# Attention: the next batch's first key and query products each one head later, none at the place behind the input transposes

### What does this kernel compute?

```python
qkv = rmsnorm(x, norm1_w) @ qkv_w + qkv_b
q, k, v = split(qkv)                       # 16 heads of 32 columns
q_prime, k_prime = relu(q), relu(k)
# causal sums over the keys, weighted by cos(pi/2 * (l - l') / L)
context = q_cos @ cumsum(k_cos v) + q_sin @ cumsum(k_sin v)
norm    = q_cos @ cumsum(k_cos)   + q_sin @ cumsum(k_sin)
output  = context / (norm + EPS)
h = x + output @ out_w + out_b
```

### Which lines change?

The four entries of `plan` for the next batch's chunks move from heads 11 to 14 to heads 12 to 15. Head 11 has no entry now, head 15 has one. All engines follow the same table. The orders among these pieces and the banks they use stay the same, and so does SyncE's list of copies.

```diff
     plan = {1: [("y", 0)], 2: [("y", 1)], 3: [("k", 2)], 4: [("q", 2)], 5: [("y", 2)], 6: [("y", 3)], 7: [("k", 3)], 8: [("q", 3)],
-            9: [("x", 0), ("x", 1)], 10: [("x", 2), ("x", 3)], 11: [("k", 4)], 12: [("q", 4)], 13: [("k", 5)], 14: [("q", 5)]}
+            9: [("x", 0), ("x", 1)], 10: [("x", 2), ("x", 3)], 12: [("k", 4)], 13: [("q", 4)], 14: [("k", 5)], 15: [("q", 5)]}
+
```

### What does the profiler show before the change?

How to read it: one execution, slowest core, us unless ns; L and a number is a source line. 1 busy time by engine, 2 the same in 40 slices (tenths; PEclk the granted TensorE clock), 3 DMA queues, 4 the chain that set the end, 5 groups by cost and what they waited for, 6 DMA issues and landing times. The chain is left out here.

```text
span 3355.7 us, 45344 instructions
## 1 busy us (share of the span) xinstructions
PE 2943.0 (88%) x14112; PEld 2379.8 (71%) x14112; DVE 1900.6 (57%) x3160; ACT 1625.4 (48%) x2874; POOL 1408.1 (42%) x1087
## 2 busy tenths in 40 slices
PE   6888889887799999999499999839898898888984
PEld 5777777776588888887388888727676677667763
DVE  4566665565422222112466666538778777787784
ACT  5666666665321111111244554437656656566562
POOL 3677676676243323333144444300423433334232
PEclk9999999998899999999799999969999999999997
DMA  4333333332411100010347677575443444344432
GB/s 131 90 87 106 98 107 84 87 90 77 142 51 38 37 25 25 25 37 26 126 127 211 175 203 196 152 185 134 116 126 102 127 128 114 113 120 114 121 104 64
DMA packets 224760, 354.15 MB, mean 106 GB/s; under 512 B 28057, under 2 KB 96161, under 8 KB 224690
## 3 DMA queue, kind: packets, MB, share of 16 engines
q1 hardware_dynamic: 224690, 353.26, 37.1%
HBM read 193.77 MB, written 109.07 MB: 90 GB/s over the span
## 5 line engine op out<-in xcount | busy, mean ns | idle before, releaser
L460 POOL TENSOR_TENSOR a_pT_l<-a_pT,a_pT_h 128x512 fp32r<-128x512 f32 (+1 forms) x384 | 418.8, 1121 | 200.7 <-ACT a_pT_h L555 200.6
L1990 ACT ACTIVATE c_pT_h<-c_ps 128x512 fp32r<-128x512 f32 x512 | 303.5, 596 | 250.2 <-PE c_ps L2165 234.6
L2051 DVE TENSOR_TENSOR c_pT_l<-c_ps,c_pT_h 128x512 fp32r<-128x512 f32 x512 | 339.2, 682 | 80.7 <-ACT c_pT_h L1990 79.3
L1005 ACT ACTIVATE m_g_f<-m_bank,m_b 128x512 f32<-128x512 f32 x128 | 88.0, 688 | 572.5 <-PE m_bank L134 572.5
L1055 DVE CAST m_g_h<-m_g_f 128x512 fp32r<-128x512 f32 x128 | 71.1, 560 | 498.8 <-ACT m_g_f L1005 498.8
L2045 DVE TENSOR_REDUCE c_nmax<-c_ps 128x1 f32<-128x1024 f32 x260 | 315.5, 1214 | 56.5 <-PE c_ps L2158 56.5
L949 POOL TENSOR_TENSOR m_g_l<-m_g_f,m_g_h 128x512 fp32r<-128x512 f32 x128 | 167.8, 1313 | 396.6 <-DVE m_g_h L1055 396.6
L2165 PE MATMUL c_ps<-c_ident,c_pr 128*128 128x128 f32 x2048 | 315.7, 278 | 12.4 <-DVE c_oT L2063 8.9
L2165 PEld LDWEIGHTS c_ps<-c_ident,c_pr 128*128 128x128 f32 x2048 | 258.6, 144 | 83.0 <-issue 11.5
L1980 ACT ACTIVATE c_pr<-c_ps,c_nmax 128x1024 f32<-128x1024 f32 x260 | 289.5, 1114 | 56.1 <-DVE c_nmax L2045 54.4
L2174 PE MATMUL c_ps<-c_pT_l,c_VS 128*128 128x512 f32 x512 | 234.7, 458 | 92.9 <-DVE c_pT_l L2051 75.5
(11 more groups left out here) (244 smaller groups left out, 7363.0 us busy)
## 6 DMA issues: line engine op xcount, KB each, us to landing
c_KS<-k_halves SPq DMA_DIRECT2D x67, 512.0 KB
c_VS<-v_halves SPq DMA_DIRECT2D x66, 512.0 KB, 5.0
v_halves<-p_V SPq DMA_DIRECT2D x16, 2048.0 KB, 6.9
c_QS<-q_halves SPq DMA_DIRECT2D x67, 256.0 KB
c_KM<-k_halves SPq DMA_DIRECT2D x67, 256.0 KB
a_QS<-a_q_h SPq DMA_DIRECT2D x256, 64.0 KB, 2.0
a_KS<-a_k_h SPq DMA_DIRECT2D x256, 64.0 KB, 2.0
k_halves<-p_kT_h SPq DMA_DIRECT2D x32, 512.0 KB, 7.9
```

The costliest lines, as they stand in the source:

```text
L460: pool.tensor_tensor(pT_l[:, m % 2, piece(j)], pT[:, m % 2, piece(j)], pT_h[:, m % 2, piece(j)].bitcast(F32), ALU.subtract).then_inc(pl_re ...
L1990: act.activation(pT_h[:, (m * KT + k) % RING, :], bank[bank_of(n)], ACT.Copy).then_inc(ph_ready, 1)
L2051: dve.tensor_tensor(pT_l[:, slot, :], bank[bank_of(n)], pT_h[:, slot, :].bitcast(F32), ALU.subtract)\
```

### How long did it take before?

| what | value |
|---|---|
| time, median of 3 runs | 3347.75 us (3347.5 to 3353.09) |
| profiled execution, its own time | 3357.51 us, span 3355.7 us |
| TensorE busy | 2943.0 us, 88% of the span |
| VectorE, ScalarE, GpSimd busy | 57%, 48%, 42% |
| 338 to 438 us (about one turn): TensorE busy | 88.76 us of 100 |
| same stretch: GpSimd, ScalarE, VectorE busy | 68.67, 64.39, 61.23 us |

### Did it help?

Faster: a run takes 0.69% less time than it did.

The changed kernel takes 3327.9 us, median of 7 runs (3321.54 to 3334.34), against 3347.75 us (3347.05 to 3353.09) before: ratio 0.9931, 95% interval 0.9917 to 0.9945. That is 0.7% faster, 20 us.

The account below looks back on a forecast made before the run. Taking TensorE to set the pace of a steady attention turn, it added 1.4 us behind the input transposes and 1.5 us at the turn's end: 7 x 2.9 = 20 us off 3347.75, giving 3328 us, range 3318 to 3341.

Parts of the forecast that it names:

- both terms of its sum: Savings in a steady attention turn: 1.4 us behind the input transposes and 1.5 us at the end of the turn.
- The end of the turn: Queries' product behind head 15 separates GpSimd's last two splits; the last outputs' 1.53 us wait vanishes, 1.5 us a turn.
- Behind the transposes: With head 11 empty, the keys' product no longer waits 2.91 us; 2.0 us saved, 0.5 if still slow, 1.4 taken.
- The order of events: After the transposes: head 9's outputs run at once, head 12's scores await VectorE's banks, then the keys' product without a wait.
- the speed of that product: Keys' product, 4.56 us after idle time, would run at 3.0 us without a wait; the alternative was staying as slow.
- The prediction's case for slower: Splits of heads 11 and 12 crowd, queries' evacuation delays the last: 1.5 us lost a turn, 3358 us; slower 0.04.

### Why was the prediction right, and which of its steps were not?

The prediction gave 3328 us in a range of 3318 to 3341, and the kernel took 3327.9. The direction and size were right; both terms of its sum were too large, and a third, unforeseen, made up for them.

**Main cause.** The empty place among the heads moved from the end of the turn, where it cost waits, to a place where TensorE waited anyway. In a steady turn, read from the two traces, the stretches in which waits changed save 1.75 us of 3.25: the wait of 1.53 us ahead of the last outputs is gone, the one of 2.91 us behind the transposes has become 2.17, and one of 0.38 has become 0.71. The other 1.50 us lie in a stretch with the same instructions and the same waits, where TensorE's clock no longer falls to 1.2 GHz. Seven turns carry the moved products: 7 x 3.25 = 23 us, and the attention phase of the two traces is 23.2 us shorter. That the low stretch is gone is seen; why it goes when the products move was not isolated.

**The end of the turn: predicted 1.5 us, measured 1.17 (1.62 - 0.45).** The argument was that with no product behind head 15, GpSimd's two splits of 3.2 us stood back to back and the last outputs waited 1.53 us for the second. That held: with a product there the wait is gone and the stretch is 1.62 us shorter. Missed was what the product does to the queue of VectorE. In the changed kernel:

```profile
419.93 1.28 POOL L446 TENSOR_TENSOR a_c_f<-a_c_f,a_o_norm 128x512 f32<-128x512 f32 x1
...
421.25 0.43 DVE L638 CAST a_cT_h<-a_c_f 128x512 fp32r<-128x512 f32 x1 [3.91 <-POOL a_c_f L446]
...
421.59 0.68 DVE L600 SCALAR_TENSOR_TENSOR a_q_l<-a_bank,a_q_h 128x512 fp32r<-128x512 f32 x1
```

VectorE's half of emptying the queries' bank stands in order behind a cast that waits 3.91 us for GpSimd. ScalarE had its half ready at 418.1 us, VectorE's ends at 422.27, and the values' product that reuses this bank waits 0.71 us. That wait took the place of one of 0.38 us, and its stretch is 0.45 us longer.

**Behind the transposes: predicted 1.4 us, measured 0.58.** The order of events came as forecast. The outputs of head 9 ran at once, and the scores of head 12 waited for VectorE; the keys' product was ready to start 8.96 us behind the second transposes, against 9.1 foreseen. The step that failed is the speed of that product. It was put at 3.0 us, or midway to 4.56, on the ground that it no longer waits itself. In the steady turn it took 4.63 us at a granted clock of 0.64, behind scores that now waited 2.01 us. With that wait filled by 8 matmuls whose results nobody reads the product took 3.09 us at 1.00. In the first two turns it ran at full clock even with the wait, and then the work behind the next batch's first scores, 40 us on, was at 0.72.

**The term that was missing: 1.50 us.** The prediction left everything behind the next batch's first scores as it was. Before, each of the seven turns had a third low stretch there (0.72 over 6 us, 18 matmuls); after, five of the seven have not (1.00, 26 matmuls). Filling the old kernel's wait of 2.91 us ahead of the keys' product with 11 useless matmuls, nothing moved, took it from 3351.16 to 3324.2 us: the keys' product took 3.13 us instead of 4.56 and the stretch behind the first scores went too. So what TensorE does in the idle time behind the transposes does bear on the clock that far on, shown by that run. It is not a simple rule of place, though. With the 8 useless matmuls in the changed kernel's wait of 2.01 us, the low stretch came back behind the first scores in the later turns too, and the time was 3325.69 us beside 3327.9, no gain. The number of low stretches in a turn (three before, two with the change, two with the change and its wait filled, one with the old wait filled) together with the waits roughly accounts for the times of these four; what decides in which turn a wait is followed by one was not settled.

"TensorE: Matmul & The Clock Gate", section "Part 1: The HAM clock gate (the "warmup" mystery)", of the Trainium skill says that the throttled state is the default and that activity releases it. The traces agree in part: the clock is at the lower level behind waits of 1.96 to 2.91 us, and filling one such wait with matmuls whose results nobody reads brought 1.00 where it had been 0.65. But not every such wait is followed by it, the one of 1.96 us in five turns of the changed kernel, for one, is not.

**Why the rigid shift, and not its parts.** Moving the keys' product alone to head 12, beside the queries' product, took 3360.56 us beside 3351.16. Moving only the second queries' product from head 14 to 15 took 3372.93, and both moves without the two middle ones 3378.66. Two products behind one head make the product at the next head wait 2.25 us for a bank, because ScalarE empties it only after the outputs that stand behind both. An empty head 14 makes the next scores wait 1.85 us, and TensorE runs at its lower clock for longer: the turn is 3.48 us longer, of which the waits explain 0.65. An empty head 11 makes them wait too, 2.17 us, but there a wait of 2.91 us goes in return. The prediction's case for slower, an empty head 11 that starves the outputs of heads 10 and 11, did not come: the steady turn of the changed kernel has no wait for GpSimd's split at all.

**How far the agreement goes.** In a turn the gains at the two places were forecast 1.15 us too high together (2.9 against 1.75), and 1.50 us behind the first scores were not forecast. The exact median is partly luck, and the changed kernel's own runs spread over 13 us. The last phase, the same code in both kernels, differs by 11.0 us between the two profiled executions, so one trace of each can't fix the size to a few us.

### What carries over to other kernels?

When every step of a pipeline carries one piece of side work, try the one empty step where the main engine waits anyway, and shift the side work as a block: two pieces in one step or a hole in the middle each brought a new wait of 1.9 to 2.3 us here, and each of the three partial shifts was slower than the kernel before. Where waits of 2 to 3 us are followed by matmuls at half clock, count the low stretches of a whole turn before and after; an edit can remove one far from where it acts, and filling one wait with throw-away matmuls is a cheap test of what the idle time really costs. Such fillers need a bank that is free at that moment, or they wait themselves: six put ahead of the last head's outputs waited 1.06 us for theirs, and the kernel took 3361.45 us beside 3352.31.

### What was unexpected of the hardware?

- One wait of 2.91 us filled with 11 throw-away matmuls removed two stretches at the lower clock in each of seven turns, one directly behind it and one over 40 us later, and 27 us of 3351 (interval 18 to 37).
- The same wait of 1.96 us behind the next batch's first scores was followed by a clock of 0.72 in all seven turns before and of 1.00 in five of seven after the change. The wait's own length does not decide it.
